# A graph network's edge layers: all gathers of rows move to POOL, with index columns that lie whole on chip

## The chip, the cores and the metric

The kernel runs on one core of one Trainium2 chip. The time is device microseconds of one launch; a run gives one time, and the median of a few runs is told. Engines are named as in the profile: PE (matrix products), PEld (their weight loads), DVE (vector), ACT (scalar), POOL (GpSimd) and SP (here only a queue that issues DMAs).

## The reference

A graph network of four layers over 6250 nodes with 128 features and 206250 edges, sorted by their destination; each layer adds to x. What matters here are the first two, which work edge by edge:

```
h = relu(layernorm(x))                                       # before each layer
# layer 0: a table of rows per node and relation, weighed, summed by destination
msg = (h @ weight)[src, rel_type] * edge_weight1 * sigmoid((h @ gate_weight)[src, rel_type])
x   = x + relu(segment_sum(msg, dst))
# layer 1: an edge network beside the gathered row, summed by destination
ef  = (relu(edge_attr @ We1 + be1) @ We2 + be2) * sigmoid(edge_weight * Wt + bt)
msg = relu(concat(h[src], ef) @ Wn1 + bn1) @ Wn2 + bn2
x   = x + segment_sum(msg, dst) + h
# layers 2 and 3: messages and graph convolutions of the same edges
```

## The kernel before

**Order.** The stages follow one another: marks of the edges' windows and the table of layer 0 (to about 194 us), edge stage 0 (194 to 3200 us, lines 950 to 1152), the table of layer 1 (to 3253), edge stage 1 (to 6276, lines 1396 to 1671), then layers 2 and 3, which use dense counts that stage 0 made beside its sums, and are bound by PE.

**Tiles.** The edges come in 101 rounds (ROUNDS) of four chunks (NB) of 512 edges; 404 chunks (NC). A chunk needs four gathers (J), each of 128 rows of 512 bytes, one row per partition: 1616 gathers in a stage. The buffer `rows` has eight slots, two halves of four, one slot for a chunk. In stage 0 the table is `table0` and PE multiplies the gathered rows with a one-hot of their destinations into a window of 64 columns, which DVE adds to `acc` (L244) before it counts `chunk_done` (L268). DVE makes the one-hots of later chunks (L232) and the pairs of node ids (L890, L892) with which PE counts edges in banks (L922); ACT flushes these (L1124). In stage 1 the table is `table1`; PE, ACT and DVE run the edge network chunk by chunk in a software pipeline of seven steps, DVE adds the gathered rows (L1653, which counts `z`), and PE and DVE do the window as before.

**Who gathers.** POOL issues one indirect DMA per gather (L1030, L1536), in a loop over groups of eight rounds. Such an instruction in a loop reads its indices from fixed columns, so SP copies the sixteen columns of each round to `staged` (L972, L1464), one of two halves. POOL waits for them once a round (`index_in`, L1025, L1530), and for each chunk that the chunk eight back is done (`chunk_done`, L1027; `z`, L1533).

SP's program (L965 to L1015, L1461 to L1524): for each of 12 groups of eight rounds it turns one column of indices into a row, and in eight portions of 16 loads them into registers and issues 128 DMAs of one row each (`rows_one_by_one`, L295 to L300), into scratch memory. Between the portions it waits until POOL's gathers of the round two before have landed and issues the load of indices for the next but one round (`reload`). At the end of a group it waits for its rows, and for the slot, and copies the 128 rows into the last place of slot 7 (L1003, L1511). So one gather in 128 is SP's. PE (L1060 to L1064) and DVE (L1643 to L1650) wait at slot 7 for fewer of POOL's gathers and for `copied`. In stage 1, `reload` also waits for `p1` and `tw` and loads the edges' features and times of that round.

**Other places.** `idx8` holds all indices of stage 0 on chip already. For stage 1, SP loads 32 columns of `src_cols` ahead (L1289), and waits for them before it stores `table1` in 13 pieces (L1295).

Of the kernel before, what the change touches and what calls it, by code (L numbers as in the profile page):

```python
# [10 lines left out]
P = 128  # L11
N = 6250
E = 206250
D = 128
# [46 lines left out]
SPR0 = 16  # L61
GATHERS = (ROUNDS - 2) // 8


def bass_gnn(nc, A):

    root = ExitStack()
    with root:
# [225 lines left out]

        def rows_one_by_one(sp, regs, table, row, rows_out, landed, first):  # L295

            sp.load(regs, row[0:1, bass.ds(first, len(regs))])
            for k, r in enumerate(regs):
                node = sp.snap(r, min_val=0, max_val=table.shape[0] - 1)
                sp.dma_start(rows_out[bass.ds(first + k, 1), :], table[bass.ds(node, 1), :]).then_inc(landed[k % 4], 16)  # L300
# [14 lines left out]
        with ExitStack() as l0:  # L315
# [634 lines left out]
            with ExitStack() as st:  # L950
                rows = lend0(2 * NB * J * D).rearrange("p (b j d) -> p b j d", j=J, d=D)
                staged = lend0(2 * NB * J, I32).rearrange("p (k c) -> p k c", k=2)
                onehot = lend0(NB * J * W).rearrange("p (b j w) -> p b j w", j=J, w=W)
                stage_row = lend0(P, I32)
# [7 lines left out]
                index_in = [sem(st, f"e0_index{k}") for k in range(2)]  # L962
                stored = [sem(st, f"e0_stored{k}") for k in range(2)]
                copied, row_in = sem(st, "e0_copied"), sem(st, "e0_row_in")
                single_in = [sem(st, f"e0_single_in{k}") for k in range(4)]  # L965
# [3 lines left out]
                @block.sync  # L969
                def _(sp):  # L970
                    def load(half, r):
                        sp.dma_start(staged[:, half, :], idx8[:, bass.ds(r * (NB * J), NB * J)]).then_inc(index_in[half], 16)  # L972

                    def reload(half, r, before):
                        for b in range(NB if half == 0 else NB - 1):
                            sp.wait_ge(rows0_in[half * NB + b], 16 * J * before)
                        load(half, r)

                    def load_row(column, landed):
                        with nc.allow_non_contiguous_dma(reason="a column of indices becomes a row"):  # L980
                            sp.dma_start(stage_row[0:1, :], idx8[:, bass.ds(column, 1)]).then_inc(landed, 16)

                    def own_rows(first):
                        rows_one_by_one(sp, regs, A["table0"], stage_row, A["table1"], single_in, first)

                    def own_gather(o, column):

                        load_row(column, row_in)
                        sp.wait_ge(row_in, 16 * o + 16)
                        sp.sem_inc(s["begun"], 1)  # L990
                        with sp.Fori(0, 4) as q:
                            m = sp.snap(o * 4 + q, min_val=0, max_val=47)
                            reload(0, 2 * m + 2, m + 1)
                            own_rows(q * (2 * SPR0))
                            sp.wait_ge(rows0_in[2 * NB - 1], 16 * (J - 1) * m + ((3 * m + 3) >> 2) * 16 + 16 * J)
                            sp.sem_inc(s["begun"], 1)
                            reload(1, 2 * m + 3, m + 1)
                            own_rows(q * (2 * SPR0) + SPR0)
                        for k in range(4):
                            sp.wait_ge(single_in[k], 4 * P * o + 4 * P)  # L1000
                        sp.sem_inc(s["begun"], 1)
                        sp.wait_ge(s["chunk_done"], (8 * o + 10) * NB)
                        sp.dma_start(rows[:, 2 * NB - 1, J - 1, :], A["table1"][0:P, :]).then_inc(copied, 16)  # L1003
                        sp.wait_ge(copied, 16 * o + 32)
                        sp.sem_inc(s["begun"], 1)
                    regs = [sp.alloc_register(f"e0_sp_n{k}") for k in range(SPR0)]
                    with nc.allow_non_contiguous_dma(reason="a first count, so that no wait is for zero"):
                        sp.dma_start(stage_row[0:1, 0:1], idx8[0:1, 0:1]).then_inc(copied, 16)
                    sp.wait_ge(copied, 16)
                    with sp.Fori(0, GATHERS) as o:  # L1010
                        own_gather(o, o * (8 * NB * J) + 10 * NB * J - 1)
                    for m in range(4 * GATHERS, (ROUNDS - 1) // 2):
                        reload(0, 2 * m + 2, m + 1)
                        if 2 * m + 3 < ROUNDS:
                            sp.wait_ge(rows0_in[2 * NB - 1], 16 * J * (m + 1) - m // 4 * 16)  # L1015
                            reload(1, 2 * m + 3, m + 1)

                @block.gpsimd
                def _(pool):
                    def one_round(half, r, before, fewer=0, first=False):  # L1020
                        if first:
                            indices = idx8[:, half * NB * J:(half + 1) * NB * J]
                        else:
                            indices = staged[:, half, :]
                            pool.wait_ge(index_in[half], 16 * before)  # L1025
                        for b in range(NB):
                            pool.wait_ge(s["chunk_done"], r * NB + b + 1)  # L1027
                            pool.sem_inc(s["begun"], 1)
                            for j in range(J - fewer if b == NB - 1 else J):
                                pool.indirect_dma_start(  # L1030
                                    rows[:, half * NB + b, j, :], None, A["table0"],
                                    bass.IndirectOffsetOnAxis(ap=indices[:, b * J + j:b * J + j + 1], axis=0),
                                ).then_inc(rows0_in[half * NB + b], 16)
                    one_round(0, 0, 0, first=True)
                    one_round(1, 1, 0, first=True)
# [4 lines left out]
                    for r in range(8 * GATHERS + 2, ROUNDS):  # L1040
                        one_round(r % 2, r, r // 2)

                @block.tensor
                def _(pe):
# [7 lines left out]
                    def one_round(half, o, before, groups):  # L1052
                        more_tiles, _, span = load_record(pe, regs, o, groups)
                        for b in range(NB):
                            slot = half * NB + b
                            sources = rows[:, slot, :, :], onehot[:, b, :, :], win[:, b % 2, :]
                            if slot == 2 * NB - 1:
                                pe.wait_ge(rows0_in[slot], 16 * (J - 1) * before + ((3 * before + 3) >> 2) * 16 + 16 * J)
                                pe.sem_inc(s["begun"], 1)
# [197 lines left out]
        bn2_row = sbuf(w_l1, "bn2_row", [TP, D + 1])  # L1257

        with ExitStack() as st:
# [4 lines left out]
            first_indices = parts_mem[:, 2 * NB * J * D:2 * NB * J * D + 2 * NB * J].bitcast(I32)  # L1264
# [12 lines left out]
            def _(sp):  # L1277
# [11 lines left out]
                sp.dma_start(first_indices, A["src_cols"][:, 0:2 * NB * J]).then_inc(s_indices, 16)  # L1289
# [106 lines left out]
        with ExitStack() as st:  # L1396
            meta = sbuf(st, "e1_meta", [1, NC, 2], I32)
            type_f = sbuf(st, "type_f", [P, COLS])
            type_i = sbuf(st, "type_i", [P, COLS], I32)
            lend1 = lender()  # L1400
            rows = lend1(2 * NB * J * D).rearrange("p (b j d) -> p b j d", j=J, d=D)
            staged = lend1(2 * NB * J, I32).rearrange("p (k c) -> p k c", k=2)
# [10 lines left out]
            stage_row = square[:, 1, 0, :].bitcast(I32)  # L1413
# [6 lines left out]
            index_in, edges_in, times_in = (  # L1420
                [sem(st, f"e1_{n}{k}") for k in range(2)] for n in ("index_in", "edges_in", "times_in"))
            copied, row_in = sem(st, "e1_copied"), sem(st, "e1_row_in")
            single_in = [sem(st, f"e1_single_in{k}") for k in range(4)]
# [38 lines left out]
            def _(sp):  # L1462
                def load_indices(half, r):
                    sp.dma_start(staged[:, half, :], A["src_cols"][:, bass.ds(r * (NB * J), NB * J)]).then_inc(index_in[half], 16)  # L1464
# [8 lines left out]
                def reload(half, r, before):  # L1473
                    for b in range(NB if half == 0 else NB - 1):
                        sp.wait_ge(rows1_in[half * NB + b], 16 * J * before)
# [11 lines left out]
                def load_row(column, landed):  # L1487
                    with nc.allow_non_contiguous_dma(reason="a column of indices becomes a row"):
                        sp.dma_start(stage_row[0:1, :], A["src_cols"][:, bass.ds(column, 1)]).then_inc(landed, 16)
# [894 lines left out]
```

## Time and profile before

| | |
|---|---|
| median of 3 runs (lowest, highest) | 8072.2 us (8070.98, 8115.24) |
| the profiled execution: its time, its span | 8106.07 us, 8104.2 us |
| busy share of the span: PE, PEld, DVE, ACT, POOL | 61%, 40%, 32%, 18%, 39% |
| gathers of layer 0, L1030: busy, idle before them | 1482.9 us, 1472.6 us |
| gathers of layer 1, L1536: busy, idle before them | 1538.3 us, 1465.5 us |

The span is the profiled execution as the hardware profiler saw it, from the first instruction to the last. "Idle before" is the time in which the engine did nothing just ahead of instructions of this group; the profile names a releaser, the semaphore event that came last. An idle engine costs time only where something waits for it. "Issue" as releaser means that nothing shown was waited for.

### The profile page before, as it was taken

What the parts mean: (1) busy time and instruction counts of PE and PEld (TensorE: products, weight loads), DVE (VectorE), ACT (ScalarE), POOL (GpSimd) and SP (SyncE); (2) the same over time, 40 slices, a digit from 0 to 9 for tenths busy, and PEclk for the clock granted to TensorE, in tenths of its full rate; (3) what the DMA queues carried; (4) which work ended last, traced back from release to release, by engine and by line L of the source; (5) the groups of instructions that cost most, each with busy time, mean ns of one, the idle gap of its engine ahead of it and who ended that gap; (6) DMA issues with size and microseconds to landing.
All of it is one profiled execution on the core that took longest, in us unless ns stands there. A gap on an engine that the chain in (4) does not pass through costs nothing. (4 is left out here: it accounts for less than half of the span.)

```text
span 8104.2 us, 102745 instructions
## 1 busy us (share of the span) xinstructions
PE 4937.2 (61%) x25343; PEld 3247.1 (40%) x25344; DVE 2593.5 (32%) x6122; ACT 1481.4 (18%) x2924; POOL 3177.3 (39%) x3357
## 2 busy tenths in 40 slices
PE   6333333333333334666565666665767999999999
PEld 3333333333333333344444444444444545444444
DVE  6444444444444444332232222232223323100000
ACT  4111111111111112222222222222222212111100
POOL 3545445554455444554445454545554000000000
PEclk9555555555555555777777777777777799999999
DMA  6122122122122212332222222222222454556565
GB/s 208 52 68 68 51 67 67 53 68 67 55 64 68 67 51 66 112 92 84 86 89 86 86 89 81 90 88 83 91 90 80 136 162 147 186 177 212 178 218 171
DMA packets 448826, 821.00 MB, mean 101 GB/s; under 512 B 235376, under 2 KB 259491, under 8 KB 432533
## 3 DMA queue, kind: packets, MB, share of 16 engines
q1 hardware_dynamic: 316738, 516.78, 19.5%
q0 software_dynamic: 111856, 215.78, 10.0%
q10 hardware_dynamic: 20140, 87.27, 2.9%
q8 instruction: 51, 0.84, 0.0%
q14 instruction: 41, 0.34, 0.0%
HBM read 702.73 MB, written 117.41 MB: 101 GB/s over the span
## 5 line engine op out<-in xcount | busy, mean ns | idle before, releaser
L1536 POOL DMA_INDIRECT parts<-scratch_table,parts x1604 | 1538.3, 959 | 1465.5 <-DMA parts<-in_src_cols 589.8
L1030 POOL DMA_INDIRECT parts<-scratch_table,parts x1572 | 1482.9, 943 | 1472.6 <-DMA parts<-idx 561.7
L195 PE MATMUL e_win<-parts 128*128 128x64 f32 x3232 | 785.1, 425 | 1488.8 <-DMA parts<-scratch_table,parts 1160.7
L195 PEld LDWEIGHTS e_win<-parts 128*128 128x128 f32 x3232 | 720.1, 328 | 1561.3 <-issue 1392.0
L1921 PE MATMUL p3S<-ring,parts 128*128 128x512 bf16 (+1 forms) x5733 | 1178.9, 368 | 23.0 <-DMA ring<-scratch_counts 16.8
L1653 DVE TENSOR_TENSOR parts<-e_p,parts 128x512 f32<-128x512 f32 x404 | 277.5, 687 | 2151.6 <-remote 1427.5
L890 DVE TENSOR_TENSOR parts<-e_iota,key_both 128x1024 bf16<-128x1024 f32 x392 | 476.4, 1215 | 1091.9 <-remote 1071.8
L1921 PEld LDWEIGHTS p3S<-ring,parts 128*128 128x128 bf16 x5733 | 543.8, 98 | 644.9 <-issue 31.7
L1589 PE MATMUL e_p<-wn1b,parts 128*128 128x128 f32 x3232 | 597.4, 329 | 263.6 <-issue 263.0
L1576 PE MATMUL e_p<-parts,we 128*128 128x512 f32 x808 | 579.5, 807 | 196.2 <-DVE parts L1660 130.1
L195 PEld LDWEIGHTS e_win<-e_onehot,e_msg 128*128 128x128 f32 x3232 | 517.5, 225 | 360.0 <-issue 358.1
L1602 ACT ACTIVATE e_msg<-parts 128x512 f32<-128x512 f32 x404 | 255.0, 631 | 2125.6 <-DVE parts L1653 1897.8
L922 PE MATMUL e_banks<-square,parts 128*128 128x98 bf16 x3160 | 364.7, 282 | 456.5 <-ACT type_mem L1124 189.0
L1589 PEld LDWEIGHTS e_p<-wn1b,parts 128*128 128x128 f32 x3232 | 493.3, 227 | 302.4 <-issue 276.4
L195 PE MATMUL e_win<-e_onehot,e_msg 128*128 128x64 f32 x3232 | 482.0, 297 | 107.0 <-issue 106.0
L1569 PE MATMUL e_p<-h,we 64*128 64x512 f32 x808 | 317.1, 871 | 361.5 <-ACT parts L1615 226.4
L922 PEld LDWEIGHTS e_banks<-square,parts 128*128 128x128 bf16 x3160 | 332.7, 155 | 486.2 <-ACT type_mem L1124 201.0
L232 DVE TENSOR_SCALAR parts<-e_iota,dst_rel,weight 128x64 f32<-128x64 f32 x1616 | 442.7, 335 | 97.8 <-issue 97.0
L1124 ACT ACTIVATE h<-e_banks 128x392 f32 x400 | 174.3, 502 | 1396.6 <-remote 1037.9
L1124 ACT ACTIVATE type_mem<-e_banks 128x392 f32 x384 | 167.6, 502 | 1227.7 <-remote 907.5
L892 DVE TENSOR_TENSOR square<-e_iota,key_both 128x784 bf16<-128x784 f32 x392 | 377.4, 963 | 0.0
L2312 DVE SCALAR_TENSOR_TENSOR new_in<-p3M,dinv,c_bias 128x128 f32<-128x128 f32 x147 | 41.6, 344 | 1027.8 <-PE p3M L2088 1027.8
(265 smaller groups left out, 4338.2 us busy)
## 6 DMA issues: line engine op xcount, KB each, us to landing
ring<-scratch_counts SPq DMA_DIRECT2D x336, 896.0 KB, 4.6
h<-in_time_rows SPq DMA_DIRECT2D x101, 1024.0 KB
h<-in_edge_T SPq DMA_DIRECT2D x101, 512.0 KB
parts<-scratch_table,parts POOLq DMA_INDIRECT x3176
scratch_table<-scratch_table SPq DMA_DIRECT2D x3072, 0.5 KB
scratch_counts<-h ACTq DMA_DIRECT2D x12, 3136.0 KB
scratch_counts<-type_mem ACTq DMA_DIRECT2D x12, 3136.0 KB
scratch_table<-type_mem SPq DMA_DIRECT2D x33, 512.0 KB
```

Of the source, the lines that this page charges most:

```text
L195: last = nc.tensor.matmul(win[:, 0:W], rows[:, j, :], onehot[:, j, :], start=(j == 0), stop=(j == J - 1))
L232: last = nc.vector.tensor_scalar(onehot[:, j, :], columns, dst_rel[:, bass.ds(c * J + j, 1)], weight[:, bass.ds(c * J + j, 1)], ALU.is_equ ...
L890: nc.vector.tensor_tensor(u["lo_hot"][:, half, :, :], u["iota"][:, 0:P].unsqueeze(1).to_broadcast([P, PPC, P]), key_both[:, 0, bass.ds(at, ...
L892: nc.vector.tensor_tensor(u["hi_hot"][:, half, :, :], u["iota"][:, P:P + PW].unsqueeze(1).to_broadcast([P, PPC, PW]), key_both[:, 1, bass. ...
L922: return nc.tensor.matmul(cols[:, :, j * PAIR:(j + 1) * PAIR], lo, hi.rearrange("p (t d) -> p t d", d=PAIR), start=start, stop=stop, skip_ ...
L1030: pool.indirect_dma_start(rows[:, half * NB + b, j, :], None, A["table0"], bass.IndirectOffsetOnAxis(ap=indices[:, b * J + j:b * J + j + 1 ...
L1124: nc.scalar.activation(block_out[half][:, :, bass.ds(at, GD)], banks[:, k % BANKS, 0:GW].rearrange("p (t d) -> p t d", d=GD), ACT.Copy).th ...
L1536: pool.indirect_dma_start(rows[:, half * NB + b, j, :], None, A["table1"], bass.IndirectOffsetOnAxis(ap=staged[:, half, b * J + j:b * J + ...
L1569: nc.tensor.matmul(p1[:, k, :], we1[half, :], edge_in[half, at, b % NB // 2, :], start=True, stop=True).then_inc(s["p1"], 1)
L1576: nc.tensor.matmul(p2[:, b % 2, :], we2[:, :], hid[:, (b - P2) % NB, :], start=True, stop=True).then_inc(s["p2"], 1)
L1589: last = nc.tensor.matmul(p3[:, b % 2, j * P:(j + 1) * P], ef[:, k, j * P:(j + 1) * P], wn1b[:, :], start=True, stop=True)
L1921: last = nc.tensor.matmul(to, parts[part][:, bass.ds(t, 1), :], counts, start=(start and part == 0), stop=(stop and part == 2))
```

## The change

POOL makes all 1616 gathers of each stage, written out one after another, with no loop. Each instruction names its own column of indices: of `idx8` in stage 0, and in stage 1 of a new tile `src_all`, which SP loads whole (808 KB) where it loaded 32 columns. POOL's waits for indices go; those for the chunk eight back stay. SP has nothing left to do in stage 0; in stage 1 it loads features and times, round by round, when `p1` and `tw` allow. PE and DVE wait at slot 7 as at any other. `type_i` moves into the memory of `msg`, which makes the room for `src_all`.

```diff
@@ stage 0, SP's program and POOL's
-                @block.sync
-                def _(sp):
...
-                    with sp.Fori(0, GATHERS) as o:
-                        own_gather(o, o * (8 * NB * J) + 10 * NB * J - 1)
...
-                            pool.wait_ge(index_in[half], 16 * before)
-                        for b in range(NB):
-                            pool.wait_ge(s["chunk_done"], r * NB + b + 1)
-                            pool.sem_inc(s["begun"], 1)
...
-                    with pool.Fori(0, GATHERS) as o:
-                        for m in range(4):
-                            one_round(0, 8 * o + 2 * m + 2, 4 * o + m + 1)
-                            one_round(1, 8 * o + 2 * m + 3, 4 * o + m + 1, fewer=m // 3)
...
+                    for c in range(NC):
+                        pool.wait_ge(s["chunk_done"], c + 1)
+                        for j in range(J):
+                            pool.indirect_dma_start(
+                                rows[:, c % (2 * NB), j, :], None, A["table0"],
+                                bass.IndirectOffsetOnAxis(ap=idx8[:, c * J + j:c * J + j + 1], axis=0),
+                            ).then_inc(rows0_in[c % (2 * NB)], 16)
@@ stage 0, PE
-                            if slot == 2 * NB - 1:
...
-                                pe.wait_ge(copied, (before >> 2) * 16 + 16)
-                            else:
-                                pe.wait_ge(rows0_in[slot], 16 * J * before + 16 * J)
+                            pe.wait_ge(rows0_in[slot], 16 * J * before + 16 * J)
@@ ahead of stage 1, SP
-                sp.dma_start(first_indices, A["src_cols"][:, 0:2 * NB * J]).then_inc(s_indices, 16)
+                sp.dma_start(src_all[:, :], A["src_cols"]).then_inc(s_indices, 16)
@@ stage 1, SP
-                with sp.Fori(0, GATHERS) as o:
-                    own_gather(o, o * (8 * NB * J) + 10 * NB * J - 1)
...
+                sp.dma_start(type_i, A["type_cols"]).then_inc(s["type_in"], 16)
+                for r in range(2, ROUNDS):
+                    sp.wait_ge(s["p1"], (r - 1) * NB)
+                    sp.wait_ge(s["tw"], (r - 1) * NB)
+                    load(r % 2, r)
@@ stage 1, POOL
...
+                for c in range(NC):
+                    if c >= 2 * NB:
+                        pool.wait_ge(s["z"], c - (2 * NB - 1))
+                    for j in range(J):
+                        pool.indirect_dma_start(
+                            rows[:, c % (2 * NB), j, :], None, A["table1"],
+                            bass.IndirectOffsetOnAxis(ap=src_all[:, c * J + j:c * J + j + 1], axis=0),
+                        ).then_inc(rows1_in[c % (2 * NB)], 16)
@@ stage 1, memory and DVE
-            type_i = sbuf(st, "type_i", [P, COLS], I32)
-            staged = lend1(2 * NB * J, I32).rearrange("p (k c) -> p k c", k=2)
+            type_i = msg[:, :, :, :].rearrange("p b j d -> p (b j d)")[:, 0:COLS].bitcast(I32)
...
-                        if slot == 2 * NB - 1:
...
-                            dve.wait_ge(copied, (eighths >> 5) * 16 + 16)
-                        else:
-                            dve.wait_ge(rows1_in[slot], (c - Z - slot) * (16 * J // SPR) + 16 * J)
+                        dve.wait_ge(rows1_in[slot], (c - Z - slot) * (16 * J // SPR) + 16 * J)
```

## Rows read from the trace of the kernel before

**Rows 1.** stretches: start:end, length, PE, PEld, DVE, ACT, POOL busy, clock, DMA, GB/s.

```profile
194.00:3200.00 3006.00, 1066.73 (x6392) 965.05 (x6392) 1295.68 (x2831) 341.91 (x784) 1513.06 (x1604) 0.50 0.21 62
...
3253.00:6276.00 3023.00, 1946.19 (x9696) 1307.76 (x9696) 864.66 (x2427) 781.33 (x1213) 1538.25 (x1604) 0.74 0.29 89
```

**Rows 2.** what POOL waited for: us in total, times, longest.

```profile
POOL parts L1536 <- DMA parts<-in_src_cols: 589.8, 76, 19.2
...
POOL parts L1030 <- DMA parts<-idx: 561.7, 50, 17.2
```

**Rows 3.** the gathers of both lines: ns least/median/most, first and last start.

```profile
L1030 POOL DMA_INDIRECT parts<-scratch_table,parts x1572: 938/944/970, 233.9 to 3188.1; - x197
...
L1030 POOL DMA_INDIRECT parts<-scratch_table,idx x32: 940/944/947, 194.0 to 232.7; - x32
...
L1536 POOL DMA_INDIRECT parts<-scratch_table,parts x1604: 938/944/1342, 3253.5 to 6250.3; - x179
```

**Rows 4.** timeline of POOL, one round of layer 0: start, us, what, [idle before, releaser].

```profile
1509.10 0.94 POOL L1030 DMA_INDIRECT parts<-scratch_table,parts  x1 [9.49 <-DVEq L268]
...
1527.82 0.94 POOL L1030 DMA_INDIRECT parts<-scratch_table,parts  x1 [0.30 <-issue]
...
1537.88 0.94 POOL L1030 DMA_INDIRECT parts<-scratch_table,parts  x1 [9.11 <-DMA parts<-idx]
```

**Rows 5.** timeline of SP in the same round.

```profile
1508.43 26.20 SPq L300 DMA_DIRECT2D scratch_table<-scratch_table  x16
...
1535.25 0.54 SPq L972 DMA_DIRECT2D parts<-idx  x1
```

**Rows 6.** timeline of DVE in the same round.

```profile
1532.29 1.23 DVE L890 TENSOR_TENSOR parts<-e_iota,key_both 128x1024 bf16<-128x1024 f32 x1 [8.92 <-remote]
...
1534.31 0.21 DVE L244 TENSOR_TENSOR acc<-acc,e_win 128x64 f32 x1
...
1537.47 0.21 DVE L244 TENSOR_TENSOR acc<-acc,e_win 128x64 f32 x1
```

**Rows 7.** timeline of POOL, tail of layer 0, the last gather of a burst.

```profile
3161.94 0.94 POOL L1030 DMA_INDIRECT parts<-scratch_table,parts  x1 [0.30 <-issue]
```

**Rows 8.** busy time by stretch, tail of layer 0.

```profile
3138.00:3168.00 30.00, 0.00 (x0) 0.00 (x0) 0.01 (x1) 0.99 (x2) 18.87 (x20) 0.50 0.43 100
```

**Rows 9.** timeline of DVE, tail of layer 0.

```profile
3168.39 0.22 DVE L244 TENSOR_TENSOR acc<-acc,e_win 128x64 f32 x1 [30.38 <-remote]
```

**Rows 10.** timeline of POOL, head of layer 0.

```profile
241.51 0.94 POOL L1030 DMA_INDIRECT parts<-scratch_table,parts  x1 [2.92 <-issue]
...
253.24 0.94 POOL L1030 DMA_INDIRECT parts<-scratch_table,parts  x1 [7.04 <-DVEq L268]
...
269.65 0.94 POOL L1030 DMA_INDIRECT parts<-scratch_table,parts  x1 [6.74 <-DMA parts<-idx]
```

**Rows 11.** timeline of DVE, head of layer 0.

```profile
285.77 1.22 DVE L890 TENSOR_TENSOR parts<-e_iota,key_both 128x1024 bf16<-128x1024 f32 x1 [7.00 <-remote]
```

**Rows 12.** timeline of POOL, last three rounds of layer 1.

```profile
6180.92 1.08 POOL L1536 DMA_INDIRECT parts<-scratch_table,parts  x1 [15.01 <-DMA parts<-in_src_cols]
...
6210.73 1.20 POOL L1536 DMA_INDIRECT parts<-scratch_table,parts  x1 [4.79 <-DVE parts L1653]
...
6229.60 1.20 POOL L1536 DMA_INDIRECT parts<-scratch_table,parts  x1 [3.94 <-issue]
```

**Rows 13.** DMA issues of the page: tile, engine, operation, KB each, median us to landing.

```profile
parts<-in_src_cols SPq DMA_DIRECT2D x1, 808.0 KB, 11.3
...
parts<-in_src_cols SPq DMA_DIRECT2D x1, 16.0 KB, 1.8
```

**Rows 14.** timeline of SP, start of the stage ahead of layer 1.

```profile
3212.62 0.43 SPq L1289 DMA_DIRECT2D parts<-in_src_cols  x1
...
3221.51 28.82 SPq L1295 DMA_DIRECT2D scratch_table<-h  x13
```

**Rows 15.** DMA queues of the page: packets, MB, share.

```profile
q8 instruction: 51, 0.84, 0.0%
```

More of the change, by code:

```diff
@@ L60 @@
 EVEN = ROUNDS // 16 * 16
-SPR0 = 16
-GATHERS = (ROUNDS - 2) // 8
 def bass_gnn(nc, A):
@@ L293, in gathers @@
             return passes[-1]
[L295 to L300, printed above, removed]
         def window_meta(eng, meta, regs, first_chunk):
@@ L970, in _ @@
-                def _(sp):
[L971 to L1009, printed above, removed]
-                    with sp.Fori(0, GATHERS) as o:
-                        own_gather(o, o * (8 * NB * J) + 10 * NB * J - 1)
[L1012 to L1016, printed above, removed]
@@ L1257, in bass_gnn @@
         bn2_row = sbuf(w_l1, "bn2_row", [TP, D + 1])
+        src_all = sbuf(w_l1, "src_all", [P, COLS], I32)
         with ExitStack() as st:
@@ L1419, in bass_gnn @@
                  ("types", "p1", "hid", "p2", "tw", "ef", "p3", "z", "msg", "type_in", "meta_in")}
[L1420 to L1423, printed above, removed]
+            edges_in, times_in = ([sem(st, f"e1_{n}{k}") for k in range(2)] for n in ("edges_in", "times_in"))
             st.callback(clear_semaphores)
@@ L1471, in load @@
                                  .to_broadcast([P, NB * CH])).then_inc(times_in[half], 16)
-                def reload(half, r, before):
-                    for b in range(NB if half == 0 else NB - 1):
-                        sp.wait_ge(rows1_in[half * NB + b], 16 * J * before)
-                    sp.sem_inc(s["begun"], 1)
-                    sp.wait_ge(s["p1"], (r - 1) * NB)
-                    sp.wait_ge(s["tw"], (r - 1) * NB)
-                    sp.sem_inc(s["begun"], 1)
-                    load_indices(half, r)
-                    load(half, r)
                 sp.dma_start(meta[:, :, :], A["meta"].unsqueeze(0)).then_inc(s["meta_in"], 16)
@@ L1484, in _ @@
                 load(1, 1)
-                sp.dma_start(type_i[:, :], A["type_cols"]).then_inc(s["type_in"], 16)
-                def load_row(column, landed):
-                    with nc.allow_non_contiguous_dma(reason="a column of indices becomes a row"):
-                        sp.dma_start(stage_row[0:1, :], A["src_cols"][:, bass.ds(column, 1)]).then_inc(landed, 16)
-                def own_rows(first):
-                    rows_one_by_one(sp, regs, A["table1"], stage_row, A["table0"], single_in, first)
@@ L1514, in _ @@
-                regs = [sp.alloc_register(f"e1_sp_n{k}") for k in range(SPR0)]
-                with nc.allow_non_contiguous_dma(reason="a first count, so that no wait is for zero"):
-                    sp.dma_start(stage_row[0:1, 0:1], A["src_cols"][0:1, 0:1]).then_inc(copied, 16)
-                sp.wait_ge(copied, 16)
-                with sp.Fori(0, GATHERS) as o:
-                    own_gather(o, o * (8 * NB * J) + 10 * NB * J - 1)
-                for m in range(4 * GATHERS, (ROUNDS - 1) // 2):
-                    reload(0, 2 * m + 2, m + 1)
-                    if 2 * m + 3 < ROUNDS:
-                        sp.wait_ge(rows1_in[2 * NB - 1], 16 * J * (m + 1) - m // 4 * 16)
-                        reload(1, 2 * m + 3, m + 1)
+                sp.dma_start(type_i, A["type_cols"]).then_inc(s["type_in"], 16)
@@ L1526, in _ @@
+                for r in range(2, ROUNDS):
+                    sp.wait_ge(s["p1"], (r - 1) * NB)
+                    sp.wait_ge(s["tw"], (r - 1) * NB)
+                    load(r % 2, r)
             @block.gpsimd
             def _(pool):
-                def one_round(half, r, before, first=False, fewer=0):
-                    if not first:
-                        pool.wait_ge(index_in[half], 16 * before)
-                    for b in range(NB):
-                        if not first:
-                            pool.wait_ge(s["z"], r * NB + b - (2 * NB - 1))
-                        pool.sem_inc(s["begun"], 1)
-                        for j in range(J - fewer if b == NB - 1 else J):
-                            pool.indirect_dma_start(
-                                rows[:, half * NB + b, j, :], None, A["table1"],
-                                bass.IndirectOffsetOnAxis(ap=staged[:, half, b * J + j:b * J + j + 1], axis=0),
-                            ).then_inc(rows1_in[half * NB + b], 16)
@@ L1540, in _ @@
-                one_round(0, 0, 0, True)
-                one_round(1, 1, 0, True)
-                with pool.Fori(0, GATHERS) as o:
-                    for m in range(4):
-                        one_round(0, 8 * o + 2 * m + 2, 4 * o + m + 1)
-                        one_round(1, 8 * o + 2 * m + 3, 4 * o + m + 1, fewer=m // 3)
-                for r in range(8 * GATHERS + 2, ROUNDS):
-                    one_round(r % 2, r, r // 2)
+                for c in range(NC):
[6 more added lines that the diff above has]
+                        ).then_inc(rows1_in[c % (2 * NB)], 16)
@@ L1627, in _ @@
                 dve.wait_ge(s["type_in"], 16)
-                nc.vector.tensor_scalar(type_f[:, :], type_i[:, :], 0.0, float(NTYPE - 1),
+                nc.vector.tensor_scalar(type_f[:, :], type_i, 0.0, float(NTYPE - 1),
                                         ALU.max, ALU.min).then_inc(s["cleared"], 1)
```

48 lines of the change are left out of this document (removed).

## The prediction

> **What bounds the kernel now.** I read the table by stage first [rows 1]. Layer 0 takes 3006 us and layer 1 takes 3023, and no engine is full in either: POOL is busy for 1513 and 1538 us, PE for 1067 and 1946. So I asked what POOL waits for. Its largest waits are for the columns of indices: 589.8 us in layer 1, 561.7 in layer 0 [rows 2]. How long is a round? Rounds 2 to 100 of layer 0 start at 233.9 and their last gather at 3188.1: with the 1.2 us of that one, 2955 / 99 = 29.9 us. In layer 1 the 101 rounds start at 3253.5 and the last gather at 6250.3; the first two go freely in some 40 us, which leaves 29.9 as well [rows 3].
>
> One round shows the pattern [rows 4]: a gather starts every 1.25 us, sixteen of them fill 1509.10 to 1528.76 (20.0 us), and POOL stands still for 9.11. SP says until when [rows 5]: its sixteen single rows take 26.20 us, only then comes the next load of indices, at 1535.25, and POOL goes on 2.63 us after it. The round is SP's rows and the load, not the 20.0 us of the gathers. Slots do not hold POOL in such a round.
>
> The less visible half is what the others do while POOL issues without a break: after a while they stop. In the same round DVE idles 8.92 us before L890, goes on at 1532.29, 3.5 us after POOL's last gather ended, and adds its first window at 1534.31; the next add is at 1537.47, so 3.16 us per chunk [rows 6]. The tail of layer 0, where SP has no rows left, shows that SP is not the cause: POOL issues gather after gather until 3162.88 [rows 7]; between 3138 and 3168 it starts 20 of them, and PE and DVE show nothing [rows 8]; DVE adds again at 3168.39, after 30.38 us [rows 9]. I cannot say why they stop, only where.
>
> **What the change removes, adds and moves.**
>
> *SP's rows and the index loads go.* POOL then runs ahead until all eight slots hold rows that wait, and from there the slots hold it, chunk by chunk. Before, this state exists only at the edges. At the head of layer 0, POOL's bursts start at 241.51 and 253.24 at a freed slot, and at 269.65 with rows in plenty [rows 10]; after that last start DVE works on for four more windows, to 278.8 (9 us), then stands for 7.00 us and shows one pair of operations [rows 11]. So I reckon by openings. From POOL's last gather to the first add is 1534.31 + 0.21 − 1528.76 = 5.8 us; that add frees a slot, POOL starts again, and in the 9 us until DVE is stopped it frees at 3.16 us each (and one load of its record per round) two or three more. An opening thus gives 3 to 3.5 chunks, and the idle time of a round of four is 5.8 × 4 / 3.5 = 6.6 to 5.8 × 4 / 3 = 7.7 us. Taken: 6.7, as the shorter bursts were followed by shorter stops (253.24's ended at 262.9 and POOL waited 6.74 for an index); round 26.7. Saved: (29.9 − 26.7) × 99 = 317 us. Bounds: no idle time, 20.0 (980 us saved), and today's 29.9 (none).
>
> *Layer 1* shows this state in its own last three rounds, where only the wait for z holds POOL: bursts start at 6180.92, 6210.73 and 6229.60 [rows 12], 32 gathers in 48.68 us, 24.3 us per round. Saved: (29.9 − 24.3) × 99 = 554 us, with the same bounds.
>
> *POOL's additions* are 12 gathers per stage, 24 × 1.25 = 30 us if POOL were the bound; both round times count sixteen gathers, so they are inside. SP's copies from the scratch table, one in eight rounds, and the waits of PE and DVE for them are inside the 29.9.
>
> The Trainium skill ("Perfetto Trace Analysis", DMA Optimizations) advises balancing DMAs over the DMA-capable engines where generating descriptors is the bottleneck, and this change takes SP's share away. By that rule alone it would cost those 30 us. In this trace SP's share sets the pace of the round, and the row of its sixteen copies speaks against the rule here.
>
> *The whole index array on chip.* Layer 0 has it already. In layer 1 SP loads 808 KB instead of 16 ahead of the stores of the table. The same array, loaded elsewhere, landed in 11.3 us [rows 13]. From the issue of today's load to the first store are 3221.51 − 3212.62 = 8.9 us [rows 14], spent on waiting for the first finished rows; that covers all but 2.4. Taken: 2, at most 11.
>
> *Written out instead of loops.* Some 2,000 POOL instructions per stage are fetched once, in blocks of about 16 KB (51 packets, 0.84 MB) [rows 15]: 16 blocks for both stages. A load of 16 KB landed in 1.8 us [rows 13]: 29 us if every block stopped POOL, none if fetched ahead. Taken: 6.
>
> *Layer 1's loads of edges and times* wait only for p1 and tw, no more for rows: earlier, never later. type_i lies in msg, which is written only steps later: nothing.
>
> **The sum.** 8106.07 (the profiled execution's own time) − 317 − 554 + 8 = 7243. The median of the runs shown is 8072.2, 34 us below it; so 7,209, or 7,210. Its own range: idle times of 4 to 8.5 us per round in both stages, rounds of 24.0 to 28.5, save 99 × 2 × (5.9 to 1.4), 1168 to 277: 6,910 to 7,800.
>
> **Rivals.**
>
> *POOL becomes the bound.* Slots come free in time, nobody is held up, and the round is 20.0 us in both stages: 8106 − 2 × 980 + 8 − 34 = 6,120. For it: DVE needs 3.16 us per chunk, 12.6 and a record's load per round, far below 20. Against it: rows 8, 11 and 12, where neither indices nor single rows play a part and the others still stop, or POOL still waits 4 to 5 us between bursts. The Trainium skill ("SBUF — State Buffer", Who interferes with whom) says that PE and ACT wait on nobody's ports, and that GpSimd and DVE block each other for one instruction at most. By that rule this rival would be the forecast; a PE that shows nothing for 30 us beside POOL's gathers does not bear it out. Chance 0.15.
>
> *The wait only moves.* If POOL's idle stays near 9 us, for slots now, only the pauses around SP's copies go: the round of rows 4 is 28.8, against the mean of 29.9, so 2 × 99 × 1.1 = 218 us: 7,860; with nothing won, 8,080. Rows 12 speak against it. Chance 0.13.
>
> *Slower: POOL opens too early.* Today's wait for indices also gives the others 9 us in every round. If a burst begins at the first free slot and itself stops DVE before it frees another, each opening yields one chunk. Rows 10 show it once: 11.7 us from 241.51 to 253.24 for four gathers, 46.9 per round. With n chunks per opening the round is 20 + 23/n (5.8 × 4 = 23), worse than 29.9 below n = 2.3. With n = 2 in both stages, 31.5: 8072 + 2 × 99 × 1.6 + 8 = 8,400; with n = 1 in layer 0 alone and layer 1 as forecast, 8072 + 99 × 17.0 − 554 + 8 = 9,210. Against it: the nine us of rows 11, and rows 12. Chance 0.15.
>
> *It does not do what it says*: gathers with fixed columns at a pace of their own. The 32 of layer 0's first two rounds read fixed columns already, at 940 to 947 ns [rows 3]. Chance 0.02.
>
> **How the numbers follow.** The forecast has 0.55, POOL as the bound 0.15, the moved wait 0.13, slower 0.15, the last 0.02. A measurement of this kernel tells about 1% from no change. Faster by over 1%: 0.55 + 0.15 + 0.09 + 0.01 = 0.80; within 1%: 0.04 + 0.01 = 0.05; slower: 0.15. The time is the likeliest case's, 7,210. The range reaches down to POOL as the bound, 6,100, and up to the moved wait with the copies gone, 7,870; outside are the slower cases and those with nothing won.
>
> **What would show it.** POOL's waits for indices gone; gaps of 4 to 6 us at L268 in layer 0 and L1653 in layer 1, one for each 12 to 16 gathers; PE and DVE still standing late in each burst; rounds of about 27 and 24 us; the stages between and after unchanged. It is wrong if the gaps vanish (then the stops need SP's traffic or very long bursts), or if bursts of four gathers with gaps of 7 us fill layer 0.

## The result, and the profile after

The changed kernel takes 6961.4 us (median of 10 runs, 6956.7 to 6970.5); the kernel before takes 8065.4 (10 runs, 7964.3 to 8115.2). The ratio is 0.866, interval 0.863 to 0.869. The forecast was 7,210, with a range of 6,100 to 7,870. The kernel before differs by up to 2% from chip to chip, so runs of one call, on one chip, are compared with each other first. Some executions, the profiled one of the kernel before (8,106 us) among them, fall into a slower state: the ratios leave these out, and e10's time below is that of its one execution outside that state, while its trace is of the other, at 7,067 us.

The page of the profiled execution after; the lines are those of the gathers, line, engine, operation, count, then busy us, mean ns, idle before:

```profile
span 6962.8 us, 85835 instructions
...
L960 POOL DMA_INDIRECT parts<-scratch_table,idx x1616 | 1528.0, 946 | 965.4 <-issue 473.9
L1397 POOL DMA_INDIRECT parts<-scratch_table,src_all x1616 | 1565.9, 969 | 874.2 <-issue 444.6
```

Idle ahead of the gathers fell from 1472.6 and 1465.5 us to 965.4 and 874.2; some 450 us of each are the 0.3 us between one gather and the next. POOL's largest waits in the edge stages after, to be read beside [rows 2]:

```profile
POOL parts L1397 <- DVE parts L1499: 423.7, 179, 4.9
POOL parts L960 <- DVEq L266: 402.8, 113, 15.9
```

No wait for an index is left; what is left are the slots. And the gathers' first and last starts, which answer to [rows 3]:

```profile
L960 POOL DMA_INDIRECT parts<-scratch_table,idx x1616: 939/947/958, 192.9 to 2609.8; - x180
...
L1397 POOL DMA_INDIRECT parts<-scratch_table,src_all x1616: 939/947/1402, 2672.4 to 5105.7; - x180
```

From the first gather of round 2 to the end of the last, 99 rounds take 24.0 us each in layer 0 (before: 29.9) and 24.2 in layer 1 (before: 29.9). That is 577 and 563 us, and the two spans differ by 8104.2 − 6962.8 = 1141: the edge stages hold all of it. (The medians differ by 1104; the trace before is of an execution 41 us above its median.)

One round of layer 0 after, POOL first. The sixteen gathers that begin with the first row are 1.25 us apart:

```profile
1120.40 0.95 POOL L960 DMA_INDIRECT parts<-scratch_table,idx  x1 [4.50 <-DVEq L266]
...
1144.55 0.95 POOL L960 DMA_INDIRECT parts<-scratch_table,idx  x1 [4.44 <-DVEq L266]
```

PE in the same round (eight matmuls of L913 count two groups as taken, which ACT waits for before it flushes them):

```profile
1126.20 0.86 PE L913 MATMUL e_banks<-square,parts 128*128 128x98 bf16 x8
...
1129.75 0.86 PE L913 MATMUL e_banks<-square,parts 128*128 128x98 bf16 x8
1132.93 1.97 PE L193 MATMUL e_win<-parts 128*128 128x64 f32 x8 [2.32 <-issue]
1142.88 0.53 PE L913 MATMUL e_banks<-square,parts 128*128 128x98 bf16 x4 [7.98 <-ACT type_mem L1041]
```

ACT, whose flushes wait for nothing but these counts:

```profile
1123.71 0.89 ACT L1041 ACTIVATE type_mem<-e_banks 128x392 f32 x2 [2.37 <-PE e_banks L913]
1142.33 0.50 ACT L1041 ACTIVATE type_mem<-e_banks 128x392 f32 x1 [17.74 <-remote]
```

DVE:

```profile
1143.14 1.23 DVE L881 TENSOR_TENSOR parts<-e_iota,key_both 128x1024 bf16<-128x1024 f32 x1 [6.76 <-remote]
...
1145.16 0.21 DVE L242 TENSOR_TENSOR acc<-acc,e_win 128x64 f32 x1
```

The reader sees what the forecast called "the others stop", and sees it more sharply. ACT flushes two groups at 1123.71, promptly after PE. The next two were multiplied by 1127.06 by PE's rows, but ACT starts on them at 1142.33, 15 us later and 2.2 us after POOL's burst ended (1140.1). PE had gone on for one more chunk and the window of the next, until it in turn needed ACT's flush, and as soon as ACT gave one, PE followed within 0.1 us (1142.83 to 1142.88). DVE's L881 waits for the same counts and starts at 1143.14. So not all signals are late: those from PE are; those from ACT and DVE arrive at once. "Remote" stands for a wait whose end the profile can place on nobody. Of the 784 flushes of layer 0, those whose count PE made 4 to 8 us into a burst start over 1 us late (after both PE's matmuls and the flush before) in two cases of three (of 175); of those made outside a burst, 2%.

The trace also holds the times at which the counts themselves arrived; the views show these only through the releasers. PE's windows (L193) and groups (L913) of this round ended, by their rows, at 1126.41, 1126.74, 1127.06, 1129.95, 1130.28, 1130.61 and 1134.90. Their counts came, taken in order, at 1132.44, 1142.22, 1143.00, 1143.09, 1143.15, 1143.21 and 1143.30. So the last window's count came 0.09 us after that of the group ahead of it, although its eight matmuls take 1.97 us. The work had long been done: the counts were held up, and then came one behind the other. The same shows in 155 of the 357 windows of layer 0 for which the trace has both counts: they lie within 0.3 us.

### The profile page after: what moved, and what is told of

It reads as the page before. It is cut to its first block and busy times, and to the rows that moved or that the text cites. A ratio compares the mean times of both kernels' runs of the same rounds, so it can differ in the third digit from the quotient of the medians.

```text
span 6962.8 us, 85835 instructions
## 1 busy us (share of the span) xinstructions
PE 4848.3 (70%) x25343; PEld 3173.7 (46%) x25344; DVE 2604.8 (37%) x6122; ACT 1484.8 (21%) x2924; POOL 3219.9 (46%) x3381
## 5 line engine op out<-in xcount | busy, mean ns | idle before, releaser
L960 POOL DMA_INDIRECT parts<-scratch_table,idx x1616 | 1528.0, 946 | 965.4 <-issue 473.9
L1397 POOL DMA_INDIRECT parts<-scratch_table,src_all x1616 | 1565.9, 969 | 874.2 <-issue 444.6
L193 PE MATMUL e_win<-parts 128*128 128x64 f32 x3232 | 791.9, 427 | 849.8 <-DVE acc L242 480.8
L193 PEld LDWEIGHTS e_win<-parts 128*128 128x128 f32 x3232 | 719.3, 328 | 941.2 <-DVE acc L242 534.3
L913 PE MATMUL e_banks<-square,parts 128*128 128x98 bf16 x3160 | 357.6, 282 | 504.5 <-issue 227.5
L1442 PE MATMUL e_p<-wn1b,parts 128*128 128x128 f32 x3232 | 556.6, 314 | 72.7 <-issue 70.3
L193 PEld LDWEIGHTS e_win<-e_onehot,e_msg 128*128 128x128 f32 x3232 | 489.3, 216 | 257.7 <-issue 256.6
L881 DVE TENSOR_TENSOR parts<-e_iota,key_both 128x1024 bf16<-128x1024 f32 x392 | 476.4, 1215 | 346.4 <-remote 234.9
L1429 PE MATMUL e_p<-parts,we 128*128 128x512 f32 x808 | 543.1, 761 | 71.0 <-DVE parts L1506 60.3
L913 PEld LDWEIGHTS e_banks<-square,parts 128*128 128x128 bf16 x3160 | 324.7, 153 | 525.2 <-issue 218.2
L1442 PEld LDWEIGHTS e_p<-wn1b,parts 128*128 128x128 f32 x3232 | 455.7, 213 | 124.4 <-issue 98.4
L193 PE MATMUL e_win<-e_onehot,e_msg 128*128 128x64 f32 x3232 | 458.2, 290 | 13.6 <-issue 12.6
```

The source lines that it names most:

```text
L193: last = nc.tensor.matmul(win[:, 0:W], rows[:, j, :], onehot[:, j, :], start=(j == 0), stop=(j == J - 1))
L881: nc.vector.tensor_tensor(u["lo_hot"][:, half, :, :], u["iota"][:, 0:P].unsqueeze(1).to_broadcast([P, PPC, P]), key_both[:, 0, bass.ds(at, ...
L913: return nc.tensor.matmul(cols[:, :, j * PAIR:(j + 1) * PAIR], lo, hi.rearrange("p (t d) -> p t d", d=PAIR), start=start, stop=stop, skip_ ...
L960: pool.indirect_dma_start(rows[:, c % (2 * NB), j, :], None, A["table0"], bass.IndirectOffsetOnAxis(ap=idx8[:, c * J + j:c * J + j + 1], a ...
L1397: pool.indirect_dma_start(rows[:, c % (2 * NB), j, :], None, A["table1"], bass.IndirectOffsetOnAxis(ap=src_all[:, c * J + j:c * J + j + 1] ...
L1429: nc.tensor.matmul(p2[:, b % 2, :], we2[:, :], hid[:, (b - P2) % NB, :], start=True, stop=True).then_inc(s["p2"], 1)
```

## The experiments

The rounds are (end of the last gather − start of the first gather of round 2) / 99, read from POOL's timeline of each run; the ratio is to the kernel before on the same chip.

| run | time, us | ratio | round, layer 0 | round, layer 1 |
|---|---|---|---|---|
| changed kernel | 6961 | 0.866 | 24.0 | 24.2 |
| e1 staged indices, no single rows | 7156 | 0.872 | 24.9 | 25.2 |
| e2 single rows beside | 7326 | 0.893 | 25.0 | 25.4 |
| e3 late release, layer 0 | 7199 | 0.877 | 26.0 | 24.6 |
| e4 early release, layer 0 | 6990 | 0.852 | 23.8 | 24.6 |
| e5 changed kernel again | 6959 | 0.864 | 24.0 | 24.2 |
| e6 half the bytes | 6954 | 0.863 | 24.0 | 24.2 |
| e7 additions in a register | 6953 | 0.863 | 24.0 | 24.2 |
| e8 four slots ahead | 6939 | 0.861 | 24.0 | 24.1 |
| e9 landing after each chunk | 7765 | 0.968 | 27.2 | 29.0 |
| e10 landing after two chunks | 6960 | | 24.1 | 25.1 |
| e11 64 rows | 6971 | 0.869 | 23.9 | 24.4 |
| e12 a fill of 0.4 us per chunk | 6928 | 0.858 | 23.7 | 24.2 |

e1 to e4 ran on one chip (before: 8,210 us), e5 to e8 on a second (8,060), e9 to e11 on a third, e12 on a fourth. Layer 1 of e3 and e4 is the changed kernel's own: 24.6 us is its round on that first chip.

**e1: was it the single rows, or the index loads?** The kernel before without SP's rows:

```
...
-    with sp.Fori(0, GATHERS) as o:
-        own_gather(o, o * (8 * NB * J) + 10 * NB * J - 1)
...
+    with sp.Fori(0, (ROUNDS - 2) // 2) as q:
...
         reload(0, 2 * m + 2, m + 1)
...
+        sp.wait_ge(rows0_in[2 * NB - 1], 16 * J * (m + 1))
+        reload(1, 2 * m + 3, m + 1)
...
```

> The kernel before with one thing taken out: SP's single rows (POOL makes all gathers, still in its loop, still from columns that SP loads for each round; PE and DVE wait at slot 7 as at the others). If SP's rows set the pace of the round, the load of indices is now issued as soon as the round before last has landed, a whole round early, and POOL is held by slots alone: rounds near 24 us, 6,960 to 7,080 us. If the load for each round and the wait for it are the cost themselves (2.6 us from the load to the first gather in each of 2 x 99 rounds, 515 us more than the changed kernel), 7,400 to 7,500 us.

7156 us, ratio 0.872 (0.870 to 0.873). POOL's largest waits in its edge stages:

```profile
POOL parts L998 <- DVEq L268: 508.3, 199, 14.8
POOL parts L1467 <- DVE parts L1577: 502.4, 161, 7.2
```

The index loads are still made, 99 per stage, and no wait for them is among POOL's. e1 alone gains 12.8%, where the whole change gains 13.4% on its own chip, and 14.8% with e4's edit on this one. So the single rows were most of it: a chore that saved POOL 24 × 1.25 = 30 us in two stages, and held it up by over 1000. The rest of the change (columns whole on chip, no loop) gives 25.2 − 24.6 = 0.6 us per round in layer 1, some 60 us there, from runs of one call. In layer 0 that call had no unchanged stage to compare with. The time lies above the 6,960 to 7,080 that I expected; the slower rounds of this chip (24.6 us in layer 1 for the changed kernel's own program, against 24.2) and these 0.6 us per round would make up the difference.

**e2: do the rows cost by their waits alone?** The changed kernel, with SP making the rows as before, unread and unawaited (layer 0's lines):

```
...
+    for q in range(8):
+        sp.wait_ge(rows0_in[r % 2 * NB + NB - 1], 16 * J * (r // 2 + 1))
+        rows_one_by_one(sp, regs, A["table0"], stage_row, A["table1"], single_in, 16 * q)
...
```

> The changed kernel, with SP's single rows as before (16 in each round, loaded from a row of indices), but into scratch memory that nobody reads and with nobody waiting for them. If the rows cost only through the waits that hung on them, 6,960 to 7,030 us. If their transfers or their issue hold up POOL's gathers or the other engines, rounds grow by 1 to 4 us: 7,160 to 7,750 us.

7326 us. Beside e3 and e4, layer 1 is 0.8 us per round slower (25.4 against 24.6), 83 us in the stage. And there is a cost that neither theory named: SP's timeline after POOL's last gather of layer 0, at 2708:

```profile
2749.59 98.16 SPq L298 DMA_DIRECT2D scratch_table<-scratch_table  x128
2854.95 0.35 SPq L1219 DMA_DIRECT2D wn1a<-in_wn  x1
```

SP is still at its last group of 128 rows, and starts the loads of the next stage 130 us late: the first gather of layer 1 comes 194 us after the last of layer 0, in the changed kernel 63. While POOL gathers, sixteen rows take SP 26 us [rows 5], more than a round, so that it falls behind even when nobody waits for it; with POOL quiet, as here, sixteen would take 98.16 / 8 = 12.3.

**e3: when does a slot come free?** In layer 0 POOL also waits for the add itself:

```
                         pool.wait_ge(s["chunk_done"], c + 1)
+                        if c >= 2 * NB:
+                            pool.wait_ge(s["added"], c - 2 * NB + 3)
```

> The changed kernel; in layer 0 POOL waits in addition for the add of the chunk eight back to end (its count by the add itself), not only for the count that DVE's queue makes ahead of it. Theory: the forecast's 5.8 us from POOL's last gather to the next opening counted L890 and L892 ahead of the add, 2.2 us, which the slot does not wait for; put back, each of some 113 openings costs 2.2 us more: 7,150 to 7,230 us, rounds of layer 0 near 26.5. Rival: a later opening finds more slots free, and the gap is made up: under 7,030 us.

7198.5 us; layer 0 takes 26.0 us per round. POOL's two openings in one stretch, and DVE:

```profile
1518.60 0.94 POOL L962 DMA_INDIRECT parts<-scratch_table,idx  x1 [6.34 <-DVEq L266]
...
1544.62 0.94 POOL L962 DMA_INDIRECT parts<-scratch_table,idx  x1 [6.35 <-DVEq L266]
```

```profile
1515.62 1.23 DVE L881 TENSOR_TENSOR parts<-e_iota,key_both 128x1024 bf16<-128x1024 f32 x1 [13.28 <-remote]
...
1517.64 0.21 DVE L242 TENSOR_TENSOR acc<-acc,e_win 128x64 f32 x1
```

Of 100 openings, 87 have gaps of 5.9 to 6.1 us (6.3 with the usual 0.3 between two gathers), at 15.7 gathers each: 20 + 5.9 × 16/15.7 = 26.0. This is the forecast's own gap in layer 0. In the changed kernel there are 132 openings with 3.0 us on average: 4.0 us after a burst of 16 gathers (51 of them), 2.2 after one of 12 (52). The theory holds, with one correction: the count is not 2.2 us ahead of the add in each opening (in the round shown above, 1144.55 against 1145.37, it is 0.8), but it lets POOL go on as soon as DVE's queue is past its wait for the window, and then some openings are very short.

**e4: released by PE.**

```
-                        pool.wait_ge(s["chunk_done"], c + 1)
+                        if c >= 2 * NB:
+                            pool.wait_ge(s["window"], c - 2 * NB + 1)
+                            pool.wait_ge(s["read"], c - 2 * NB + 1)
```

> The changed kernel; in layer 0 POOL waits for PE's own counts (the window of the chunk eight back, and its further windows) in place of DVE's. PE runs one or two chunks ahead of DVE's add. If the slot's release through DVE is what the openings wait for, layer 0 gains 1 to 3 us per opening: 6,650 to 6,860 us. Rival: PE's counts are what is held up while POOL issues gathers, to POOL as to ACT and DVE; then nothing is gained, 6,900 to 7,020 us.

6990 us on the chip of e1 to e3, layer 0 at 23.8 us per round. POOL's wait for slots there:

```profile
POOL parts L962 <- remote: 423.2, 195, 7.2
```

Half as many openings again (196 against 132), each two thirds as long (1.9 us), with eight gathers instead of twelve: 3.8 us of gap per round, where the changed kernel has 4.0. Their releaser is "remote", as with ACT's late flushes: PE's counts reach POOL late too, as the rival had it. The changed kernel's layer 0 was not run on that chip, so a gain of a few tenths of a us per round is neither shown nor excluded; the 100 to 300 us of the first theory are not there.

**e5 to e8: bytes, a pause, slots.** e6 gathers 64 values per index in place of 128 (the other half of each slot keeps what was there), e7 adds eight times to a register after each chunk's gathers, e8 waits for the chunk four back (layer 0's lines; layer 1 alike):

```
e6  rows[:, c % (2 * NB), j, 0:D // 2], None, A["table0"].rearrange("n (k d) -> (n k) d", k=2)
e7  for _ in range(8): pool.reg_add(idle, idle, 1)
e8  pool.wait_ge(s["chunk_done"], max(c + 1 + NB, 2 * NB))
```

> The changed kernel as it is, on the chip of these runs, to be compared with. Within 1% of its ratio of 0.866 to the kernel before; layer 0 and layer 1 at 24.0 to 24.6 us per round.

> The changed kernel with gathers of half the bytes: each takes 64 of 128 values per row (the other half of each slot holds what was there, so the sums are of other values). Issue, count and pace of the gathers stay. If what stops PE, ACT and DVE hangs on POOL's issuing of gathers, the gaps stay as they are: within 60 us of the control. If it hangs on the bytes in flight, the gaps shrink by half or more: 100 to 400 us faster than the control.

> The changed kernel; after each chunk's four gathers POOL makes eight additions in a register (some 0.4 us), so that its own floor is 21.6 us per round in place of 20. If PE's counts get through only about 2 us after the last gather, so short a pause lets none through and each round gets longer by 0.5 to 1.6 us: 100 to 320 us slower than the control. If it is the density of the gathers that holds them up, the pauses replace the gaps: the same as the control or up to 300 us faster.

> The changed kernel with POOL held to four chunks ahead of the consumer in place of eight, so that bursts get short. The rival 'POOL opens too early' in its pure form: with one or two chunks per opening and a gap of 3.6 us each, 20 + 14.4/n, 27 to 34 us per round, 600 to 2000 us slower than the control. If short bursts end before the counts of PE are held up (after some 5 us), the gaps are only those of the consumer: 24 us per round or less, the same as the control or faster.

All four lie within 21 us, and their rounds within 0.1. e6: the bytes in flight are not what holds PE's counts. e7 tested nothing: its trace has as many instructions as the changed kernel's, 85835, and none of the additions is among POOL's, although the trace of the kernel before shows 600 operations on registers there. The gathers stay 1.25 us apart across chunks. e8 refutes the way in which I had put the rival: the number of slots ahead does not decide how many chunks an opening yields (13.3 gathers, against 12.6 in e5). I read it so, without a run that shows it: the opening, the burst that it starts and the late counts that follow make a loop that runs from DVE's count to DVE's count, whichever slot is counted. Of e8's 20 us, 14 lie after the edge stages (1834 us after the last gather, against 1848).

**e9, e10: a real pause.** POOL waits until the gathers have landed (layer 0's lines; layer 1 alike).

```
+                        if c % n == n - 1:          # e9: n = 1, e10: n = 2
+                            pool.wait_ge(rows0_in[c % (2 * NB)], 16 * J * (c // (2 * NB) + 1))
```

> The changed kernel; after each chunk's four gathers POOL waits until these have landed, so that there is a real pause in every burst. Its own floor is then 4 x 1.25 us and 1 to 2 us of landing, 24 to 28 us per round. If PE's counts get through only when POOL has been quiet for 2 us and more, the pauses add to the gaps: rounds of 28 to 31 us, 800 to 1300 us slower than the changed kernel's 6,960 us. If such a pause lets the counts through, the gaps go and only the floor is left: 24 to 26 us per round, 6,960 to 7,350 us.

> As the run before, with the wait after every second chunk: floor 8 x 1.25 us and 1 to 2 us, 22 to 24 us per round. If such a pause lets PE's counts through: 22 to 24 us, 6,560 to 6,960 us, perhaps faster than the changed kernel. If not, pause and gap add up: 26 to 28 us per round, 7,350 to 7,750 us.

e9 has bursts of four gathers (4.7 us) and pauses of 1.8. Its flushes in layer 0, by groups (busy us, mean ns, then the idle time before them and who ended it):

```profile
L1043 ACT ACTIVATE h<-e_banks 128x392 f32 x400 | 177.3, 494 | 1199.3 <-issue 802.7 <-PE e_banks L913 396.6
L1043 ACT ACTIVATE type_mem<-e_banks 128x392 f32 x384 | 170.0, 494 | 1137.8 <-issue 752.7 <-PE e_banks L913 385.1
```

The same two groups in e5:

```profile
L1041 ACT ACTIVATE h<-e_banks 128x392 f32 x400 | 176.9, 500 | 1046.3 <-remote 783.6 <-PE e_banks L913 174.5 <-issue 87.5
L1041 ACT ACTIVATE type_mem<-e_banks 128x392 f32 x384 | 170.0, 501 | 998.8 <-remote 774.8 <-PE e_banks L913 148.6 <-issue 71.5
```

In e5, 1558 us of these waits end late on nobody's account. That the rows of e9 show none says little, as its trace has only 138 of the 784 counts (745 in e5); the starts decide. Of e9's 784 flushes the latest starts 0.5 us after PE's matmuls and the flush before have ended; in e5, 194 start over 1 us after. And of 404 adds of layer 0 not one starts over 2 us after PE's window and DVE allow it (81 in the changed kernel). With bursts this short PE's counts are in time. But now POOL is the bound: PE waits for rows that POOL has just gathered, 6.8 us per chunk, and the kernel is 800 us slower. The counts come through, as one half of the expectation had it, but the gain is not there, because the pauses cost 7.2 us per round where the gaps cost 4.0. The run does not tell whether it is POOL's quiet that lets the counts through or that no gather is in flight, as it has both at once. In e10, with eight gathers in a burst, counts come late again (149 of the 234 made 4 to 8 us into a burst), and its layer 0 needs the same 24.1 us with two pauses of 2 us instead of one of 4. Neither theory gave that.

**e11: half the rows.** `rows[0:64, ...]`, `idx8[0:64, ...]`, and alike in layer 1; the upper 64 partitions keep what was there.

> The changed kernel with gathers of 64 rows in place of 128 (the lower 64 partitions; the others keep what was there, so the sums are of other values): as many instructions, half the rows and bytes in each. If the instruction takes as long, and the gaps stay, what holds up PE's counts hangs on the issuing of gathers alone: within 60 us of 6,960. If it hangs on the single rows (their descriptors), the instruction or the gaps shrink: 6,100 to 6,800 us.

6971 us. The instruction takes 0.90 us in place of 0.95, gathers follow at 1.21 in place of 1.25, sixteen save 0.7 us, and the gaps of layer 0 grow by 0.5 per round (452 us in all, against 398): 23.9 per round. So the late counts do not hang on the number of rows, and the round hardly follows POOL's pace.

**e12: a short pause.** A `memset` of a tile after each chunk's gathers.

> The changed kernel; after each chunk's four gathers POOL's engine fills a small tile of its own (384 values per partition, an estimate of 0.4 us from its 0.2 us for 128 in the trace), so that it really issues no gather for that long: floor near 22 us per round. If a short pause in every burst lets PE's counts through as the long one of the run before last did, 21.8 to 22.6 us per round: 6,530 to 6,690 us, faster than the changed kernel. If it takes the 1.6 us of that run, the gaps stay and the pauses replace part of them: 24.0 to 25.5 us per round, 6,950 to 7,260 us.

6928 us (ratio 0.858, interval 0.852 to 0.864).

```profile
L967 POOL MEMSET e_quiet<- 128x384 f32 x404 | 176.2, 436 | 0.2
```

POOL spends 176 us more in each stage, and the stages take no longer (layer 0 is 33 us shorter than in the changed kernel); its waits for slots fall to 266 and 285 us. The pauses take the place of part of the gaps, as the second theory had it, though the time lies below its 6,950 to 7,260. A pause this short does not let the counts through: all 194 flushes whose count PE made 4 to 8 us into a burst start over 1 us late. It is the fastest time measured, 0.5% below the changed kernel and 0.2% below e8, and on another chip than either; the intervals of the ratios overlap, so it is not shown to be better.

## Why the forecast was right, and where it was not

*SP's rows pace the round.* Right: the waits for indices are gone, and e1 shows that the rows, not the loads, were their cause.

*Layer 1, 24.3 us per round from its own tail.* Measured 24.2; 554 us forecast, 563 measured. The two rounds at the end of the kernel before [rows 12] were a fair sample of a hundred; on the chip of e3 and e4 the round is 24.6.

*Layer 0, 26.7 us per round.* Measured 24.0; 317 us forecast, 577 measured. This term is off by 260 us, a little more than the whole miss of 249. What was mis-sized is the gap of an opening, 5.8 us, "that add frees a slot". The slot is freed by the count that DVE's queue makes (line 268 of the kernel before), and the queue runs ahead of DVE. e3 puts the add back and gets 26.0. I had read the time at which an operation ended [rows 6] where the program frees the slot from the queue; the timeline of the head [rows 10] shows POOL starting at 253.24, on the releaser "DVEq", not DVE. After a burst of 16 gathers that makes the gap 4.0 us in place of e3's 5.9; the rest, down to the mean of 3.0, is that shorter bursts have shorter gaps, where the forecast took one gap for all. The size of an opening, 3 to 3.5 chunks, was measured as 3.0. That the time still fell into the range is owed to the range, which reached down to rounds without any gap, and not to this term.

*12 more gathers, the whole index array, the written-out program.* 8 us forecast; nothing is left over for them: 577 + 563 = 1140 of 1141. SP's first store of the table comes 9.1 us after its load of `src_all` (8.9 before), and instruction fetches grew by 21 packets on one queue without a stall of POOL that the waits show.

*34 us between profiled execution and median.* The changed kernel's profiled execution lies 3 us above its median. The offset belonged to that one execution of the kernel before.

*Rivals.* POOL did not become the bound: it waits 403 and 424 us for slots. The Trainium skill ("SBUF — State Buffer", Who interferes with whom) says that only the port pair shared by DVE and GpSimd causes contention, in which PE has no part. In the rows above PE's matmuls indeed start while POOL issues (1121.29 to 1132.93), and what others wait for are its counts. So the rule did not contradict the stop, I had looked at the wrong sign of it. The wait did not merely move. Bursts of four gathers, each with its own gap, are 24 of 133 in layer 0; the rest yield two to four chunks, so the slower case did not come.

*What stays open.* Why PE's counts come late while POOL issues gather upon gather. That it is the counts and not the work is read from the times of the counts themselves, not from the rows of the matmuls. (The Trainium skill, "Perfetto Trace Analysis", Summary: the profiler window per engine type, says that a matmul's recorded end is an estimate and that the propagation of its semaphore is not in it.) In the round above the row of a window ends at 1126.41 and its count comes at 1132.44. Shown is that the lateness does not hang on the bytes (e6) or the rows of a gather (e11), that fills of 0.44 us do not end it (e12), and that bursts of 4.7 us with pauses of 1.8, in which the gathers also land, do not have it (e9). Nor is it settled why layer 0 needs 23.7 to 24.1 us per round in the changed kernel, e4, e6, e8, e10, e11 and e12 alike, however the 4 us without gathers are cut into gaps.

## What to carry to other kernels

Before a chore is given to a free queue, compare the time of that queue's portion with the round of the others: sixteen single-row copies of 26 us in a round of 20 turned SP into the clock of the kernel. A wait's releaser in the profile may be an engine's queue; price an opening from the instruction that really counts, not from the operation next to it. The tail of a stage, where one constraint has ended, can show what happens when it is removed: it gave the round of layer 1 to 0.1 us. The head of layer 0 was there too, and was read wrong.

## What the runs showed of the hardware

While POOL issued gathers 1.25 us apart, semaphore counts of PE's matmuls reached ACT and DVE late: by ACT's starts up to 17 us (once 32, beside the 40 gathers at the head of layer 0), for counts made from some 4 us into a burst on, and until 2.4 us after its end (the median of the late flushes; three in ten came through within the burst). Held-up counts then came in the order of PE's program, 0.06 to 0.1 us apart at their closest. Counts of ACT reached PE within 0.1 us in the same time, those of DVE's queue reached POOL within 0.3.
